# Second layer's attention: four heads' value products issued together over the array's four 32-column groups, one step later

## The diff under test

The product of the values is no longer made head by head. After steps 4, 8 and 12, and after step 0 of the next batch, TensorE makes it for the four heads of the group before, with the loops turned around: key block outside, head inside, so that each four products in a row write to the four different 32-partition groups of bank 3 (the array's four 32-column groups). One increment of `a_used` goes with a group instead of with a head. The number of products and their shapes stay as they were. The squared scores need seven tiles instead of four (`SQ_OF`: six for three heads of each of two groups, one shared by the fourth heads), and the transposed q and k keep two groups instead of four to make room. The tasks move by one step to fit, the copy of bank 3 (`finish_group`) comes a step later, and the last group of the last batch is attended behind the last step. Apart from this, the high part of q and k is written as fp32r, so that it is rounded, where it was a plain copy.

```diff
@@ -66,22 +66,22 @@
 
 RING = 4
 POOLS_ROWS = 2
-SQ = 4
+SQ_OF = [1, 2, 3, 0, 4, 5, 6, 0]
 STEP_TASKS = [
+    [],
     [("den", 3)],
-    [("out", 0)],
-    [("out", 1), ("turn", 1, 0), ("turn", 1, 1), ("turn", 1, 2), ("turn", 1, 3)],
-    [("hid", 0), ("hid", 1)],
-    [("den", 0), ("hid", 2), ("hid", 3)],
-    [("hid", 4), ("hid", 5), ("turn", 2, 0), ("turn", 2, 1)],
-    [("turn", 2, 2), ("turn", 2, 3), ("hid", 6), ("hid", 7)],
+    [("turn", 1, 0), ("turn", 1, 1), ("turn", 1, 2), ("turn", 1, 3), ("hid", 0)],
+    [("out", 0), ("hid", 1)],
+    [("out", 1), ("hid", 2)],
+    [("den", 0), ("hid", 3), ("hid", 4), ("turn", 2, 0), ("turn", 2, 1)],
+    [("turn", 2, 2), ("turn", 2, 3), ("hid", 5), ("hid", 6), ("hid", 7)],
     [("xT", 0), ("xT", 1)],
-    [("den", 1), ("qk", 0), ("qk", 1), ("qk", 2), ("qk", 3)],
-    [("turn", 3, 0), ("turn", 3, 1), ("v", 0)],
+    [("qk", 0), ("qk", 1), ("qk", 2), ("qk", 3)],
+    [("den", 1), ("v", 0), ("turn", 3, 0), ("turn", 3, 1)],
     [("turn", 3, 2), ("turn", 3, 3), ("v", 1)],
     [("y", 0)],
-    [("den", 2), ("y", 1)],
-    [("turn", 0, 0), ("turn", 0, 1)],
+    [("y", 1)],
+    [("den", 2), ("turn", 0, 0), ("turn", 0, 1)],
     [("turn", 0, 2), ("turn", 0, 3)],
     [],
 ]
@@ -98,6 +98,7 @@
 ORDER = [task for tasks in STEP_TASKS for task in tasks]
 LEAD_ORDER = [task for task in ORDER if of_next(task)]
 TAIL = [task for task in ORDER if of_before(task)]
+FIRST_ORDER = [task for task in ORDER if not of_before(task)]
 LAST_ORDER = [task for task in ORDER if not of_next(task)]
 FIRST_TASK = len(LEAD_ORDER) - len(TAIL)
 
@@ -107,6 +108,8 @@
     known = isinstance(b, int)
     if known and b == -1:
         n, rounds = LEAD_ORDER.index(task), 0
+    elif known and b == 0:
+        n, rounds = len(LEAD_ORDER) + FIRST_ORDER.index(task), 0
     elif known and b == B:
         n, rounds = FIRST_TASK + len(LAST_ORDER) + TAIL.index(task), B - 1
     else:
@@ -301,9 +304,9 @@
         hstd = sb("hstd", [P, 2 * H1])
         hrstd = sb("hrstd", [P, 2 * H1])
         pack = sb("pack", [P, 2 * H1, 4, HD1])
-        packT = sb("packT", [P, H1, S], F32R)
+        packT = sb("packT", [P, 2, GROUPS, S], F32R)
         vaug = sb("vaug", [P, ST, H1, 32])
-        sq = [sb(f"sq{n}", [P, K1COLS]) for n in range(SQ)]
+        sq = [sb(f"sq{n}", [P, K1COLS]) for n in range(max(SQ_OF) + 1)]
         osb = sb("osb", [P, S])
         rden = sb("rden", [P, S // 2])
         oN = sb("oN", [P, GROUPS, S])
@@ -570,7 +573,7 @@
                 for n, (lo, blocks) in enumerate(((0, 1), (512, 2), (1024, 1))):
                     pool.wait_ge(sq_rdy, 3 * (H1 * b + h) + n + 1)
                     settle(pool)
-                    s = sq[h % SQ][:, lo:lo + blocks * P].rearrange("p (n c) -> p n c", c=P)
+                    s = sq[SQ_OF[h % 8]][:, lo:lo + blocks * P].rearrange("p (n c) -> p n c", c=P)
                     nc.gpsimd.affine_select(out=s, in_=s, compare_op=ALU.is_ge, fill=0.0, base=0, pattern=[[0, blocks], [1, P]], channel_multiplier=-1).then_inc(sq_cut, 1)
 
             def pack_low(b, gr):
@@ -586,7 +589,7 @@
 
                 for n in range(2):
                     product_taken(pool, b - 1, ("v", n))
-                need(pool, a_used, H1 * (b - 1) + 4 * gr + 4)
+                need(pool, a_used, GROUPS * (b - 1) + gr + 1)
                 settle(pool)
                 nc.gpsimd.tensor_copy(vaug[:, :, 4 * gr:4 * gr + 4, 0:HD1], v_sb[:, :, 64 * gr:64 * gr + 64].rearrange("p t (h d) -> p t h d", d=HD1)).then_inc(vaug_rdy, 1)
 
@@ -606,7 +609,7 @@
                             split_hidden(b, task[1])
                     if h % 4 == 0 and (h < 12 or more):
                         pack_low(*((b, h // 4 + 1) if h < 12 else (b + 1, 0)))
-                    if h == 0:
+                    if h == 1:
                         values(b, 3)
                     if h == 2 and more:
                         row_deviation(b + 1)
@@ -740,23 +743,23 @@
                 for n, (lo, w) in enumerate(((0, 512), (512, 512), (1024, 256))):
                     act.wait_ge(s1_ps, 3 * (H1 * b + h) + n + 1)
                     if n == 0:
-                        need(act, a_used, H1 * b + h - SQ + 1)
-                    nc.scalar.activation(sq[h % SQ][:, lo:lo + w], bank(n, 0, w), ACT.Square).then_inc(sq_rdy, 1)
+                        need(act, a_used, GROUPS * b + h // 4 - (0 if h % 4 == 3 else 1))
+                    nc.scalar.activation(sq[SQ_OF[h % 8]][:, lo:lo + w], bank(n, 0, w), ACT.Square).then_inc(sq_rdy, 1)
 
             def pack_high(b, gr):
 
                 act.wait_ge(qk_norm, GROUPS * b + gr + 1)
                 q = qk1[:, 0:H1, :]
                 k = qk1[:, H1:2 * H1, :]
-                nc.scalar.copy(pack[:, 0:H1, 0:2, :], spread(q, 2, 2)).then_inc(pack_hi, 1)
-                nc.scalar.copy(pack[:, H1:2 * H1, 0:4:2, :], spread(k, 2, 2)).then_inc(pack_hi, 1)
+                nc.scalar.copy(pack[:, 0:H1, 0:2, :].bitcast(F32R), spread(q, 2, 2)).then_inc(pack_hi, 1)
+                nc.scalar.copy(pack[:, H1:2 * H1, 0:4:2, :].bitcast(F32R), spread(k, 2, 2)).then_inc(pack_hi, 1)
 
             def evacuate(b, task):
 
-                m = place(b, task)[0]
                 kind = task[0]
                 if kind not in ("xT", "qk", "v", "turn", "hid"):
                     return
+                m = place(b, task)[0]
                 product_made(act, b, task)
                 if kind == "xT":
                     nc.scalar.copy(xTb_hi[:, task[1], :], bank(m)).then_inc(x1_hi, 1)
@@ -771,7 +774,7 @@
                     nc.scalar.copy(v_sb[:, 2 * n:2 * n + 2, :].rearrange("p t d -> p (t d)"), bank(m)).then_inc(taken[m], 1)
                 elif kind == "turn":
                     _, gr, n = task
-                    nc.scalar.copy(packT[:, n // 2 * H1 // 2 + 2 * gr + n % 2, :], bank(m)).then_inc(taken[m], 1)
+                    nc.scalar.copy(packT[:, gr % 2, n, :], bank(m)).then_inc(taken[m], 1)
                 else:
                     c = task[1]
                     act.wait_ge(tern_rdy, 1)
@@ -785,12 +788,12 @@
                 nc.scalar.activation(hstd[:], hvar[:], ACT.Sqrt).then_inc(hstd_rdy, 1)
 
             def finish_group(b, gr):
-                act.wait_ge(a_used, H1 * b + 4 * (gr + 1))
+                act.wait_ge(a_used, GROUPS * b + gr + 1)
                 need(act, oN_rdy, 2 * (GROUPS * b + gr))
                 nc.scalar.copy(osb[:], bank(3)).then_inc(osb_rdy, 1)
 
             def batch(b):
-                more = not (isinstance(b, int) and b == B - 1)
+                first, more = isinstance(b, int) and b == 0, not (isinstance(b, int) and b == B - 1)
                 for h in range(H1):
                     if h + 1 < H1:
                         square(b, h + 1)
@@ -804,11 +807,15 @@
                     if h % 4 == 0:
 
                         act.wait_ge(sq_cut, 3 * (H1 * b + h + 2))
-                        nc.scalar.activation(sq[(h + 1) % SQ][:], sq[(h + 1) % SQ][:], ACT.Square).then_inc(a_act, 1)
+                        root = sq[SQ_OF[(h + 1) % 8]][:]
+                        nc.scalar.activation(root, root, ACT.Square).then_inc(a_act, 1)
+                        if h:
+                            finish_group(b, h // 4 - 1)
+                        elif not first:
+                            finish_group(b - 1, GROUPS - 1)
                     if h % 4 == 3:
                         if h < 8 or more:
                             head_deviation(*((b, h // 4 + 2) if h < 8 else (b + 1, h // 4 - 2)))
-                        finish_group(b, h // 4)
 
             act.wait_ge(table_ld, TABLES)
             for task in LEAD_ORDER:
@@ -822,6 +829,7 @@
             with act.Fori(1, B - 1) as b:
                 batch(b)
             batch(B - 1)
+            finish_group(B - 1, GROUPS - 1)
 
         @block.vector
         def _(dve):
@@ -1206,7 +1214,8 @@
 
             def fourth_power(b, h):
                 dve.wait_ge(sq_cut, 3 * (H1 * b + h + 1))
-                v.tensor_tensor(sq[h % SQ][:], sq[h % SQ][:], sq[h % SQ][:], ALU.mult).then_inc(a_rdy, 1)
+                power = sq[SQ_OF[h % 8]][:]
+                v.tensor_tensor(power, power, power, ALU.mult).then_inc(a_rdy, 1)
 
             def divide(b, task, n):
 
@@ -1596,21 +1605,22 @@
                     need(pe, sq_rdy, 3 * (H1 * b + h - 1) + n + 1)
                     for kb in blocks:
                         c, w = K1BLOCK[kb]
-                        last = mm(ps[:, c:c + w], packT[r, (H1 + h) // 2, kb * P:(kb + 1) * P], packT[r, h // 2, kb * P:S], start=True, stop=True)
+                        last = mm(ps[:, c:c + w], packT[r, h // 4 % 2, 2 + h // 2 % 2, kb * P:(kb + 1) * P], packT[r, h // 4 % 2, h // 2 % 2, kb * P:S],
+                                  start=True, stop=True)
                     last.then_inc(s1_ps, 1)
 
-            def attend1(b, h):
-                gr, hj = h // 4, h % 4
-                if hj == 0:
-                    need(pe, osb_rdy, GROUPS * b + gr)
```

(22 more changed lines are left out.)

## What the kernel has to compute

```python
# B, S, D = 4, 512, 256; H, D_head = 16, 16
q = layernorm(apply_rope(q, cos, sin), ln_scale, ln_bias)
k = layernorm(apply_rope(k, cos, sin), ln_scale, ln_bias)
...
a = jnp.einsum('bhnd,bhmd->bhnm', q, k) ** 4
a = jnp.tril(a)
denom = jnp.sum(a, axis=-1, keepdims=True)
out = jnp.einsum('bhnm,bhmd->bhnd', a / denom, v)
out = out.transpose(0, 2, 1, 3).reshape(b, n, e) @ w_out
...
h = jax.nn.gelu(ternary_linear(xn, W1, b1), approximate=False)
x = x + out + fp4_activation(ternary_linear(h, W2, b2))
```

## Where the time went without the edit

| | |
|---|---|
| time, median of 3 executions | 1579.13 us (1577.1 to 1584.43) |
| span of the profiled execution | 1568.8 us (its own time was not kept apart from the three) |
| busy over the span: TensorE, VectorE, GpSimd, ScalarE | 86%, 66%, 50%, 46% |
| mean granted TensorE clock | 0.943 |
| the products with the values (L1613) | 512 matmuls, 152.1 us busy |
| the scores (L1599) | 256 matmuls |

### Profiler output for the unedited kernel

How to read it: one execution, slowest core, us unless ns; L and a number is a source line. 1 busy time by engine, 2 the same in 40 slices (tenths; PEclk the granted TensorE clock), 3 DMA queues, 4 the chain that set the end, 5 groups by cost and what they waited for, 6 DMA issues and landing times.

```text
span 1568.8 us, 23655 instructions
## 1 busy us (share of the span) xinstructions
PE 1353.2 (86%) x7496; PEld 976.4 (62%) x7496; DVE 1035.6 (66%) x1712; ACT 719.8 (46%) x1596; POOL 777.0 (50%) x892
## 2 busy tenths in 40 slices
PE   4977879999999999999997788866689989989894
PEld 3756557767776777778885565644545656556552
DVE  5569845655565555567775777745487876787675
ACT  2333244535544444454443364632276474574740
POOL 1237635545455444534235877856265463463533
PEclk9888889999999999999999899987889999999997
DMA  6000032212212112100201223534000000000001
GB/s 222 1 1 1 2 93 71 67 46 91 65 44 92 56 54 75 61 11 1 81 1 41 74 55 47 82 41 41 10 1 1 1 1 1 0 0 0 1 1 53
DMA packets 27919, 62.16 MB, mean 40 GB/s; under 512 B 5649, under 2 KB 12434, under 8 KB 27442
## 3 DMA queue, kind: packets, MB, share of 16 engines
q1 hardware_dynamic: 18818, 38.73, 7.5%
q0 software_dynamic: 7712, 20.98, 7.1%
q10 hardware_dynamic: 1296, 1.36, 0.3%
HBM read 52.66 MB, written 8.39 MB: 39 GB/s over the span
## 4 chain that ended last, share of the span: by engine, by line
PE 23%; issue 10%; DVE 9%; POOL 8%; ACT 4%; DMA 1%; POOLq 0%; DVEq 0%; ACTq 0%
PE ps L1613 5%; POOL grow L496 3%; POOL pr L512 2%; PE ps L1511 2%; PE ps L1454 2%; PE ps L1599 2%; PE ps L1564 2%; PE ps L1315 1%; PE ps L1440 1%; PE ps L1317 1%; PE ps L1316 1%; PE ps L1586 1%; DVE acc L990 1%; POOL pack L583 1%; DMA grow<-expert_rows,slot_now 1%
## 5 line engine op out<-in xcount | busy, mean ns | idle before, releaser
L1511 PE MATMUL ps<-pT,vt 128*128 128x512 f32 (+3 forms) x512 | 164.7, 462 | 68.7 <-DVE pT L1048 66.9
L512 POOL TENSOR_SCALAR pr<-pr,rl 128x128 f32<-128x128 f32 (+3 forms) x256 | 218.8, 867 | 0.1
L505 POOL TENSOR_TENSOR qs<-qs,rope_q 128x512 f32<-128x512 f32 x64 | 82.8, 1293 | 257.9 <-ACT qs L693 243.6
L680 ACT ACTIVATE pr<-ps,nmax 128x128 f32<-128x128 f32 (+3 forms) x256 | 132.1, 524 | 142.4 <-DVE nmax L1005 128.7
L1454 PE MATMUL ps<-kr,qr 128*128 128x128 f32 (+3 forms) x512 | 185.4, 486 | 0.0
L1511 PEld LDWEIGHTS ps<-pT,vt 128*128 128x128 f32 x512 | 99.1, 202 | 132.2 <-DVE pT L1048 73.7
L574 POOL TENSOR_SCALAR_AFFINE_SELECT sq<-sq 128x128 f32<-128x128 f32 (+1 forms) x192 | 86.0, 468 | 142.2 <-ACT sq L744 142.2
L713 ACT COPY ctxT<-ps 128x512 f32<-128x512 f32 x64 | 37.4, 585 | 255.5 <-PE ps L1511 255.5
L1613 PE MATMUL ps<-sq,vaug 128*32 128x512 f32 (+3 forms) x512 | 152.1, 440 | 2.5 <-DVE sq L1209 2.5
L1005 DVE TENSOR_REDUCE nmax<-ps 128x1 f32<-128x128 f32 (+3 forms) x256 | 114.9, 486 | 43.8 <-PE ps L1455 39.4
L1440 PE MATMUL ps<-wo,ctxT 128*128 128x256 f32 x512 | 131.6, 402 | 9.3 <-DVE acc L982 8.6
(11 more groups left out here) (221 smaller groups left out, 3337.2 us busy)
## 6 DMA issues: line engine op xcount, KB each, us to landing
wgu<-in_wgu SPq DMA_DIRECT2D x32, 384.0 KB, 3.3
wraw<-in_wqkv SPq DMA_DIRECT2D x9, 768.0 KB, 4.6
wdn<-in_wdn SPq DMA_DIRECT2D x32, 192.0 KB, 3.4
expert_rows<-eo POOLq DMA_DIRECT2D x32, 128.0 KB, 3.0
acc<-in_x SPq DMA_DIRECT2D x4, 512.0 KB, 6.0
xn_rows<-xn SPq DMA_DIRECT2D x4, 512.0 KB, 3.4
wo<-in_wo SPq DMA_DIRECT2D x8, 256.0 KB, 2.6
grow<-expert_rows,slot_now POOLq DMA_INDIRECT x96, 3.8
```

The lines of the kernel that those rows point to most:

```text
L512: nc.gpsimd.tensor_scalar(row, row, rl[:, qb:qb + 1], 1.0, ALU.mult, ALU.mult).then_inc(norm_rdy, 1)
L680: nc.scalar.activation(pr[(j - 1) % 2][:, c:c + n], ps[:, 3 * 512 + c:3 * 512 + c + n], ACT.Exp, bias=nmax[:, qb:qb + 1], accum_out=lsum[: ...
L1511: last = mm(bank(7, kb * P, S), unit_v[:, kb, hh * HD:(hh + 1) * HD], pT[:, c:c + w], start=n == 0, stop=n == 3)
```

## On the chip

New time over old: 1.0062, so slower.

The changed kernel takes 1582.5 us (median of 20 executions, 1575.0 to 1592.5) against 1573.1 us for the kernel before (20 executions): a ratio of 1.0062, with a 95% interval of 1.0039 to 1.0084. It is slightly slower, where 1519 us had been forecast (from the 1579 us of three executions of the kernel before; the twenty give 1573 us).

A forecast was written before the change was run, and what follows sets the result against it. TensorE, 367.0 of 400 us busy, was taken to bound the second layer; afterwards VectorE's 297 us plus some 40 us of waits, about 338 us. Sum: 1579 - 62 + 2, about 1519 us, range 1492 to 1548 us.

The forecast's parts named there:

- TensorE set the pace of the second layer before: Second layer's stretch: TensorE sets the pace, 367.0 of 400 us busy, and ScalarE and VectorE wait for it.
- four fp32 products on different column groups overlap: Products with the values: four column groups run at once; four heads take 3.5 us, floored by 32 weight loads.
- TensorE's stage work falls by 95 us: Second layer: products with the values fall from 152.1 to 56 us, leaving TensorE at about 270 us.
- the clock left out of the sum since it was near full: TensorE in the second layer: clock near full, so it gives nothing.
- VectorE's waits come to 40 us in all: Second layer: uneven work against TensorE's heavy steps, attention's lumps included, and GpSimd's low part add some 40 us of waits.
- four heads in a lump cost 9 us if nothing overlaps: Second layer without overlap: products in lumps of over 9 us delay scores and other engines; about 1588 us.
- VectorE is the next limit: Second layer after the change: VectorE's 297 us are the limit; with some 40 us of waits, about 338 us.
- The rival named, no overlap, 1588 us: Column groups do not overlap, TensorE keeps 367 us, about 1588 us; chance of slower by over 0.5%: 0.06.
- The rounding of the high part: Rounded copy, extra squared-score tiles and the tail's last group together: a microsecond or two against the gain.

## Afterwards

### Why the prediction was wrong

The main cause of the measured outcome: TensorE's work did get shorter, but its place as the limit was taken by VectorE and the waits between the engines, not by VectorE's work alone. VectorE stood still for 119 us of the 410 us stage, where the forecast had 40. Two parts of the change, for which it had those 40 us alone, cost more. The new order of the tasks puts TensorE behind VectorE's division, and the kernel is 24 us faster once the denominators' products are moved. Gathering four heads a step later costs 18 to 19 us without the interleaving. The interleaving over the column groups gives 33 us back. The sum, by ratios to the kernel before: grouped a step later, in a good order of tasks, the heads one after the other, 1.0121; with the interleaving added 0.9913; with the changed order of tasks added 1.0062. In the changed order of tasks the interleaving gives 24 us (27 by the ratios), and the noise leaves open whether that differs from 33.

- **That TensorE set the pace of the second layer before.** Right. It was busy 367 of 400 us there, and with 47 us of VectorE's work taken out the kernel before got only 0.5% faster (ratio 0.9952).
- **That four fp32 products on different column groups overlap.** Right, and better than assumed. The trace has 32 instructions in 2.36 us at the full clock, where 8 took 2.34 us: four times the rate. The prediction had taken 3.5 us, from the weight loads of 110 ns one after another; they don't add up that way. By the Trainium skill, page "TensorEngine Tiling (Array Packing)", section "Theoretical Speedup", a small dimension of at most 32 gives up to 4 times; the trace agrees, 2.36 us for four heads.
- **That TensorE's stage work falls by 95 us, with the clock left out of the sum since it was near full.** This step failed first. The products with the values did fall, from 152.1 to 46.3 us, but TensorE's whole work fell by only 60 us, from 367.0 to 307.3 us. With less to do TensorE pauses more; behind two pauses looked at closely the granted clock was 0.57 and 0.50, and the mean over the stage fell from 0.98 to 0.81. So unchanged work grew: the transposes of q and k from 32.7 to 49.1 us, and the same group of 32 products with the values takes 4.49 us at the lower clock in place of 2.36. With redundant products in the pauses the clock rose to 0.87 and the kernel was 11 us faster, though TensorE had more to do.
- **That the changed places of the tasks cost nothing, and that VectorE's waits come to 40 us in all.** This step failed most: the waits were 119 us. The prediction did not follow the ring of four PSUM banks. The denominators' bank is freed by VectorE in its next step; the changed order has the fourth product behind it in the same step (or early in the next), so TensorE waits for VectorE to finish a head's squares and half a division: 47.0 us of idle time ahead of the transposes in the stage, in 14 waits. With the denominators' product moved to the end of its step, and two transposes a step earlier, that wait went, and the kernel took 1558 us, 14 us under the kernel before. Not all of the idle time went: the transposes then waited 39.6 us for GpSimd's low part of q and k.
- **That four heads in a lump cost 9 us if nothing overlaps (1588 against 1579 us), and are covered by the 40 us of waits if something does.** Too small. With the good order of tasks and the heads one after the other the kernel was 1.2% slower than before (1591 us), for the same busy time of TensorE in the stage (364 and 366 us). Some overlap is left there: four heads took 6.94 us, where they had taken 9.4 us apart. The trace shows TensorE's pauses and a clock of 0.86; how the cost divides between the lumps, the later step and the clock was not isolated.
- **That VectorE is the next limit.** Right for the kernel with the denominators moved: 46 us less of VectorE's work there gave 31 us (1558 to 1527 us). But with 40 us of waits on top the prediction was still too low, as that kernel's stage takes 390 us for 301 us of VectorE's work, and not 338. Of the 89 us of waits 50 are for GpSimd's low part of q and k (26 us before the change, 57 in the changed kernel) and 26 for the denominators' product. Why the wait for the low part doubled was not isolated.
- **The rival named, no overlap, 1588 us.** That its time lies near the measured 1582.5 us is chance, as its mechanism did not happen: the products do overlap. With the interleaving taken out the changed kernel took 1606 us.
- The rounding of the high part, priced at next to nothing, costs nothing that can be seen: with the plain copy the kernel took 1582.2 us.

### What to carry to other kernels

When a change shortens the busiest engine's work, write down for each buffer ring who frees the slot and in which of its steps, and count from there to the next product that wants it; a task moved by one place can put the fast engine behind the slow one. Take the second engine's work plus its waits as the new floor, and read those waits from its own rows before the change: VectorE already stood still for 103 of 400 us there. Work out TensorE's part at the clock that it will have once it pauses, not at the one that it had. Price a regrouping and an interleaving apart: here one cost 19 us and the other gave 33.

### What the runs showed of the hardware

Matmuls of two fp32 operands with 32 columns of weights, issued in turn to four different column groups, ran at four times the rate of the same ones on one column group (32 instructions in 2.36 us against 8 in 2.34 us), each with its own weight load and with the four groups' moving tensors different. The order of issue decides it: with a head's 8 instructions one after the other on one column group, then the next head's on the next, the same 32 took 6.94 us, also at a granted clock of 1.00. A stretch of 4 us in which TensorE was busy for 1.47 us was still granted 1.00, and the next one, fully busy, 0.57; in another, after a pause of 4.23 us, the granted clock was 0.50 when work had come back (1284 to 1288 us) and 0.78 in the 4 us behind. Redundant matmuls in such pauses raised the stage's clock from 0.81 to 0.87, and the kernel was 11 us faster; in the kernel with the denominators moved, twice as many of them (101 us in place of 49), most of which did not fit a pause, raised the clock to 0.93, and the kernel was 29 us slower.
